# Zero products ahead of TensorE jobs, re-sorted side work and another split of the input products in a state-space and expert kernel on eight cores

## What was changed

In stage 0 zero products stand ahead of the bias turn, chunk 0's turn and the first convolution; a "fill" now writes into the bank of the job that follows it, after that bank is free. Five stand ahead of chunk 1's B turn, ten (256 columns) inside chunk 2's turn, and one ahead of each own unit. The near inputs go from 9 on TensorE, 3 on VectorE and 4 on GpSimd to 6, 6 and 4, the own inputs from 6 on TensorE and 10 on GpSimd to 4 and 12. The states are summed two units behind the scan instead of three. The side work is re-sorted: VectorE takes the statistics of chunk 3 and the constants ahead of chunk 1's convolution, and from ScalarE the copies of chunk 0's B, chunk 3's turn and chunk 3's u, from GpSimd one half of chunk 3's u; ScalarE takes the copy of chunk 3's B; GpSimd issues three of the four expert loads earlier and the last one later.

```diff
--- before.py
+++ after.py
@@ -36,15 +36,16 @@
 H_RING, P_RING = 3, 2
 
 
-PE_INPUT = {'near': (3, 4, 5, 6, 9, 10, 12, 13, 14), 'far': (0, 5, 7, 9, 10, 12, 13, 15), 'own': (1, 2, 3, 6, 8, 14)}
-DVE_INPUT = {'near': (0, 1, 15), 'far': (3, 4), 'own': ()}
-DIAG_ACT = {'near': (10, 13), 'far': (0,), 'own': (2, 3, 6)}
+PE_INPUT = {'near': (5, 6, 10, 13, 14, 15), 'far': (0, 5, 7, 9, 10, 12, 13, 15), 'own': (2, 11, 12, 15)}
+DVE_INPUT = {'near': (0, 1, 2, 3, 4, 8), 'far': (3, 4), 'own': ()}
+DIAG_ACT = {'near': (13, 14), 'far': (0,), 'own': (2,)}
 ACT_AHEAD = 1
-POOL_C = (0, 5, 11, 13)
+POOL_C = (1, 3, 11, 12)
 DIAG_AHEAD = 2
-C_AHEAD, SUM_LAG, WEIGH_LAG, POOL_LAG = 0, 3, 1, 3
-
-START_FILL, OWN_FILL, UNIT_FILL = 18, 8, 0
+C_AHEAD, SUM_LAG, WEIGH_LAG, POOL_LAG = 0, 2, 1, 3
+
+START_FILL, OWN_FILL, UNIT_FILL = 18, 8, 1
+TURN_FILL = (0, 0, 10, 0)
 LAST_FILL = (2, 0, 0)
 CHAIN_FILL = {"gated": 0, "xn2": 6, "second": 2, "route": 5}
 BATCHES = ((0, 0, 4), (1, 0, 1), (1, 1, 4), (2, 0, 4), (3, 0, 4))
@@ -54,74 +55,78 @@
 
 STEPS = {
     "pe": {
-        0: [("turn", 0, 0), ("fill", 0, 0), ("bias", 0, 0), ("head", 1, 0), ("fill", 0, 4), ("conv", 0, 1), ("turn", 1, 0),
-            ("z", 0, 0), ("z", 0, 1)],
-        1: [("br", 0, 0), ("turn", 2, 0), ("conv", 1, 1)],
-        2: [("bt", 0, 0), ("ut", 0, 0), ("z", 1, 0)],
-        3: [("conv", 2, 1)],
-        6: [("z", 1, 1)],
-        9: [("br", 1, 0), ("ut", 1, 0)],
-        11: [("bt", 1, 0), ("z", 2, 0)],
+        0: [("fill", 0, 3), ("bias", 0, 0), ("fill", 0, 9), ("turn", 0, 0), ("head", 1, 0), ("fill", 0, 6), ("conv", 0, 1)],
+        1: [("turn", 1, 0)],
+        2: [("z", 0, 0), ("z", 0, 1), ("br", 0, 0), ("bt", 0, 0), ("turn", 2, 0)],
+        3: [("conv", 1, 1)],
+        4: [("ut", 0, 0), ("z", 1, 0), ("conv", 2, 1)],
+        5: [("z", 1, 1)],
+        8: [("br", 1, 0)],
+        10: [("ut", 1, 0), ("fill", 0, 5), ("bt", 1, 0)],
+        12: [("z", 2, 0)],
         13: [("z", 2, 1)],
-        14: [("br", 2, 0), ("bt", 2, 0), ("ut", 2, 0)],
-        15: [("turn", 3, 0)],
-        21: [("conv", 3, 0)],
-        22: [("conv", 3, 1)],
-        24: [("gate", 3, 0)],
-        25: [("gate", 3, 1), ("z", 3, 0)],
-        29: [("z", 3, 1)],
-        33: [("br", 3, 0)],
+        14: [("br", 2, 0)],
+        15: [("bt", 2, 0), ("ut", 2, 0)],
+        16: [("turn", 3, 0)],
+        18: [("conv", 3, 0)],
+        20: [("conv", 3, 1)],
+        21: [("gate", 3, 0)],
+        24: [("gate", 3, 1)],
+        26: [("z", 3, 0)],
+        28: [("z", 3, 1)],
+        32: [("br", 3, 0)],
         39: [("bt", 3, 0)],
-        45: [("ut", 3, 0)],
+        44: [("ut", 3, 0)],
     },
     "act": {
-        0: [("std", 0, 0), ("std", 1, 0), ("norm", 0, 0), ("std", 2, 0), ("turn", 0, 0), ("decays", 0, 0), ("bias", 0, 0),
-            ("silu", 0, 0), ("silu", 0, 1), ("std", 3, 0), ("turn", 1, 0), ("soft", 0, 0), ("soft", 0, 1), ("norm", 2, 0)],
-        1: [("norm", 2, 1), ("turn", 2, 0), ("silu", 1, 0)],
-        2: [("silu", 1, 1), ("silu", 2, 0), ("bt", 0, 0)],
-        3: [("soft", 1, 0)],
-        4: [("silu", 2, 1)],
-        7: [("soft", 1, 1)],
-        9: [("std", 4, 0), ("br", 1, 0)],
+        0: [("std", 0, 0), ("std", 1, 0), ("bias", 0, 0), ("norm", 0, 0), ("std", 2, 0), ("decays", 0, 0), ("turn", 0, 0),
+            ("silu", 0, 0), ("silu", 0, 1), ("std", 3, 0), ("soft", 0, 0), ("turn", 1, 0), ("norm", 2, 0), ("soft", 0, 1)],
+        1: [("norm", 2, 1), ("turn", 2, 0)],
+        2: [("std", 4, 0), ("silu", 1, 0)],
+        3: [("silu", 1, 1), ("silu", 2, 0)],
+        4: [("soft", 1, 0)],
+        5: [("silu", 2, 1)],
+        6: [("soft", 1, 1)],
+        9: [("br", 1, 0)],
         10: [("ut", 1, 0)],
-        12: [("norm", 3, 1)],
         13: [("soft", 2, 0), ("soft", 2, 1)],
-        14: [("br", 2, 0), ("bt", 2, 0)],
-        17: [("turn", 3, 0)],
-        23: [("silu", 3, 0), ("silu", 3, 1)],
-        24: [("gate", 3, 0)],
-        25: [("soft", 3, 0)],
+        14: [("br", 2, 0)],
+        15: [("bt", 2, 0), ("norm", 3, 1)],
+        23: [("silu", 3, 0), ("silu", 3, 1), ("gate", 3, 0)],
         27: [("gate", 3, 1)],
-        30: [("soft", 3, 1)],
-        34: [("sigm", 3, 0), ("br", 3, 0), ("part", 3, 0)],
-        38: [("part", 3, 1)],
-        48: [("part", 3, 2), ("ut", 3, 0)],
+        30: [("soft", 3, 0)],
+        31: [("soft", 3, 1)],
+        39: [("br", 3, 0)],
+        40: [("sigm", 3, 0), ("bt", 3, 0), ("part", 3, 0)],
+        48: [("part", 3, 1)],
+        51: [("part", 3, 2)],
     },
     "dve": {
-        0: [("stats", 0, 0), ("stats", 1, 0), ("shift", 0, 0), ("bias", 0, 0), ("shift", 1, 0), ("norm", 0, 1), ("norm", 1, 0),
-            ("stats", 2, 0), ("head", 1, 0), ("conv", 0, 0), ("shift", 2, 0), ("norm", 1, 1), ("stats", 3, 0), ("delta", 0, 0),
-            ("R", 0, 0), ("shift", 3, 0), ("br", 0, 0), ("delta", 0, 1), ("R", 0, 1), ("conv", 1, 0)],
+        0: [("stats", 0, 0), ("shift", 0, 0), ("bias", 0, 0), ("stats", 1, 0), ("norm", 0, 1), ("shift", 1, 0), ("norm", 1, 0),
+            ("stats", 2, 0), ("head", 1, 0), ("shift", 2, 0), ("norm", 1, 1), ("conv", 0, 0), ("stats", 3, 0), ("delta", 0, 0),
+            ("shift", 3, 0), ("R", 0, 0), ("br", 0, 0), ("delta", 0, 1), ("R", 0, 1), ("bt", 0, 0), ("stats", 4, 0),
+            ("const", 0, 0), ("conv", 1, 0)],
         1: [("conv", 2, 0), ("ut", 0, 0)],
-        3: [("delta", 1, 0), ("R", 1, 0)],
-        6: [("stats", 4, 0), ("delta", 1, 1)],
-        8: [("shift", 4, 0)],
-        10: [("bt", 1, 0), ("halo", 3, 0), ("const", 0, 0)],
-        11: [("R", 1, 1)],
-        13: [("delta", 2, 0), ("delta", 2, 1)],
-        14: [("R", 2, 0), ("R", 2, 1), ("norm", 3, 0), ("ut", 2, 0)],
+        2: [("delta", 1, 0)],
+        5: [("delta", 1, 1)],
+        9: [("R", 1, 0), ("bt", 1, 0)],
+        12: [("delta", 2, 0), ("R", 1, 1), ("delta", 2, 1)],
+        14: [("R", 2, 0), ("R", 2, 1), ("shift", 4, 0), ("halo", 3, 0), ("norm", 3, 0), ("ut", 2, 0)],
+        15: [("turn", 3, 0)],
         30: [("delta", 3, 0), ("delta", 3, 1)],
-        42: [("bt", 3, 0)],
+        41: [("u", 3, 1)],
+        47: [("ut", 3, 0)],
     },
     "pool": {
-        1: [("u", 0, 0), ("u", 0, 1)],
-        4: [("experts", 0, 0), ("u", 1, 0)],
-        5: [("experts", 0, 1)],
-        9: [("experts", 0, 2)],
-        11: [("u", 1, 1)],
-        16: [("experts", 0, 3), ("u", 2, 0)],
-        18: [("u", 2, 1)],
-        35: [("u", 3, 0), ("u", 3, 1), ("rest", 3, 0)],
-        47: [("rest", 3, 1)],
+        2: [("experts", 0, 0), ("experts", 0, 1)],
+        3: [("u", 0, 0), ("u", 0, 1)],
+        6: [("u", 1, 0), ("experts", 0, 2)],
+        7: [("u", 1, 1)],
+        18: [("u", 2, 0), ("u", 2, 1)],
+        43: [("u", 3, 0)],
+        45: [("rest", 3, 0)],
+        50: [("rest", 3, 1)],
+        56: [("experts", 0, 3)],
     },
 }
 
@@ -474,8 +479,6 @@
                     "bt": (bt_copied[c], 1), "ut": (ut_copied[c], 1)}[step]
 
         pe_jobs = [job for q in sorted(STEPS["pe"]) for job in STEPS["pe"][q] if job[0] != "fill"]
-        quiet = [job[0] for job in STEPS["pe"][0]]
-        assert "fill" not in quiet[quiet.index("conv"):] and all(job[0] != "fill" for q in STEPS["pe"] if q for job in STEPS["pe"][q])
 
         def place_free(pe, *job):
 
@@ -1284,10 +1287,17 @@
             def transpose(o, i, one):
                 return t.matmul(o, i, one, start=True, stop=True, is_transpose=True, skip_group_check=True)
 
+            def fill(bank, count, start=True):
+
+                for _ in range(count):
+                    t.matmul(bank, still[:], still[:, 0:1].broadcast_to([P, bank.shape[1]]), start=start, stop=start, skip_group_check=True)
+
             def turn(c):
                 place_free(pe, "turn", c, 0)
                 dst = result("turn", c, 0)
                 for k in range(1 if c == HEAD else 0, KT):
+                    if k == 2:
+                        fill(dst[:, 0, k * P:], TURN_FILL[c])
                     pe.wait_ge(*normed_tile(c, k))
                     for h in range(DH):
                         last = transpose(dst[:, h, k * P:(k + 1) * P], xn[:, c % 2, k, h * P:(h + 1) * P], ident[:])
@@ -1434,18 +1444,15 @@
                                             start=(n == 0 and h == 0), stop=False, skip_group_check=True)
                     last.then_inc(y_summed, 1)
 
-            def fill(bank, count, start=True):
-
-                for _ in range(count):
-                    t.matmul(bank, still[:], still[:, 0:1].broadcast_to([P, CH]), start=start, stop=start, skip_group_check=True)
-
             pe.wait_ge(still_made, 1)
             fill(banks[:, 7], START_FILL)
             pe.wait_ge(ident_made, 2)
             for q, (part, n, h) in enumerate(units):
-                for step, c, i in STEPS["pe"].get(q, ()):
+                jobs = STEPS["pe"].get(q, ())
+                for k, (step, c, i) in enumerate(jobs):
                     if step == "fill":
-                        fill(banks[:, 7], i)
```

(2 more changed lines are left out.)

## The computation

```python
x = L0_attn_x                                   # (2, 2048, 256) float32
x = x + _L0_attn_ref(_layernorm(x), ...)        # selective state space, D = 256, STATE = 16, CONV = 4
x = x + _L0_ffn_ref(_layernorm(x), ...)         # 8 experts, top 2, and a shared expert

def _ssm_forward(x, ...):
    xc = silu(causal_conv(x, conv_w) + conv_b)
    delta = softplus(xc @ Wd.T + bd)
    Bm, Cm = xc @ Wb.T, xc @ Wc.T
    A = -exp(log_a)
    def step(h, inputs):                        # over the tokens of a sequence
        h = exp(A * dt) * h + dt * xt * bt      # (b, d, n)
        return h, einsum('bdn,bn->bd', h, ct)
    y = scan(step)
    return (y * sigmoid(x @ Wg.T + bg)) @ Wo.T + bo
```

## The kernel as it stood

| | before |
|---|---|
| time, median of 3 runs | 248.17 us (248.06 to 249.7) |
| time of the profiled execution | 245.97 us, slowest core's span 244.2 us |
| busy PE, DVE, ACT, POOL | 206.8, 187.7, 151.3, 106.2 us |
| mean granted clock of the cores | 0.964 to 0.979 |
| chain that ended last | PE 54%, DVE 19%, issue 10%, ACT 7%, DMA 4%, POOL 3% |
| last near unit, last far unit, first own scan (core 0) | 87.2, 140.3, 140.53 us |
| one unit's input on TensorE (16 products, L1407) | 1.95 us |
| one near unit's input on VectorE (L1106), on GpSimd (L640) | 1.22, 2.36 us |

### One profiled run, no edit

The page is one execution under the profiler, slowest core; times in us unless marked ns, Lnnn a source line. Parts: engine busy times, 40 slices in busy tenths (PEclk is TensorE's granted clock), DMA queues, the critical chain, the costliest instruction groups (busy, mean ns, idle before and its releaser), DMA issues.

```text
span 244.2 us, 3349 instructions; the slowest of 8 cores (238.8 to 244.2 us)
## 1 busy us (share of the span) xinstructions
PE 206.8 (85%) x1113; PEld 140.2 (57%) x1113; DVE 187.7 (77%) x339; ACT 151.3 (62%) x234; POOL 106.2 (43%) x77
## 2 busy tenths in 40 slices
PE   8589283999899798779979895986779999999994
PEld 3232131377575773267879774965657756465573
DVE  2885579447988993999598999999999765255754
ACT  2486568697995899778999986243442042362551
POOL 1103200869724078369999659079673001000000
PEclk9999869599999999999999999999999999999999
DMA  5900302169896376532361302301100000000002
GB/s 140 295 6 0 104 35 86 17 86 165 95 150 105 96 106 245 140 118 87 99 172 46 123 7 71 103 0 43 43 3 0 0 0 0 3 0 1 1 3 86
DMA packets 8257, 17.59 MB, mean 72 GB/s; under 512 B 1072, under 2 KB 3632, under 8 KB 8112
## 3 DMA queue, kind: packets, MB, share of 16 engines
q1 hardware_dynamic: 6656, 13.94, 20.5%
q0 software_dynamic: 1152, 3.15, 8.8%
q10 hardware_dynamic: 432, 0.29, 0.5%
HBM read 19.73 MB, written 0.79 MB: 84 GB/s over the span
## 4 chain that ended last, share of the span: by engine, by line
PE 54%; DVE 19%; issue 10%; ACT 7%; DMA 4%; POOL 3%; DVEq 0%; SPq 0%; POOLq 0%; ACTq 0%
PE banks L1407 15%; PE banks L1433 7%; PE banks L1327 5%; DVE xin L1132 5%; PE banks L1337 5%; PE banks L1568 4%; PE banks L1560 4%; DVE xn L1147 3%; DMA Bb<-bc_far 3%; DVE R L997 2%; POOL ring L637 2%; PE banks L1522 2%; PE banks L1515 2%; PE banks L1285 2%; DMA xin<-x 2%
## 5 line engine op out<-in xcount | busy, mean ns | idle before, releaser
L1407 PE MATMUL banks<-diag,uT 128*128 128x128 f32 x496 | 59.5, 277 | 6.1 <-DVE ring L1117 5.1
L1407 PEld LDWEIGHTS banks<-diag,uT 128*128 128x128 f32 x496 | 57.5, 192 | 12.4 <-issue 10.9
L1117 DVE SCALAR_TENSOR_TENSOR ring<-banks,ring 128x1024 f32<-128x1024 f32 x32 | 37.9, 1220 | 7.5 <-ACT ring L859 3.6
L637 POOL TENSOR_TENSOR ring<-u,Bb 128x1024 f32<-128x1024 f32 x12 | 28.4, 2382 | 14.2 <-DVE ring L1114 7.2
L1433 PE MATMUL banks<-xn,ident 128*128 128x256 f32 x128 | 30.1, 381 | 1.8 <-DVE xn L1147 1.6
L1433 PEld LDWEIGHTS banks<-xn,ident 128*128 128x128 f32 x128 | 24.1, 190 | 6.4 <-DVE xn L1147 2.4
L863 ACT ACTIVATE banks<-delta_own,negA 128x512 f32<-128x512 f32 x20 | 13.0, 683 | 23.0 <-DVE xin L1132 23.0
L1114 DVE SCALAR_TENSOR_TENSOR ring<-banks,ring 128x512 f32<-128x512 f32 x32 | 20.5, 682 | 6.3 <-PE banks L1407 3.8
L590 POOL TENSOR_SCALAR_AFFINE_SELECT diag<-BT 128x512 f32<-128x512 f32 (+1 forms) x17 | 14.8, 878 | 20.4 <-ACT BT L773 15.6
L640 POOL TENSOR_TENSOR ring<-u_own,Bb 128x1024 f32<-128x1024 f32 x10 | 23.4, 2356 | 0.0
L1132 DVE TENSOR_TENSOR_SCAN xin<-banks,h_first,ring 128x512 f32<-128x512 f32 (+1 forms) x20 | 23.3, 1211 | 0.0
(11 more groups left out here) (166 smaller groups left out, 348.2 us busy)
## 6 DMA issues: line engine op xcount, KB each, us to landing
Bb<-bc_far SPq DMA_DIRECT2D x8, 512.0 KB, 3.9
wuT<-w_up POOLq DMA_DIRECT2D x4, 384.0 KB, 8.8
wdT<-w_down POOLq DMA_DIRECT2D x4, 384.0 KB, 10.6
Bb<-bc_own SPq DMA_DIRECT2D x3, 512.0 KB, 3.7
xpT<-w_tail SPq DMA_DIRECT2D x1, 1032.0 KB, 9.2
xin<-x SPq DMA_DIRECT2D x2, 512.0 KB, 8.2
Bb<-bc_near SPq DMA_DIRECT2D x2, 512.0 KB, 4.3
Cb<-bc_own SPq DMA_DIRECT2D x4, 256.0 KB, 4.7
```

Of the source, the lines that this page charges most:

```text
L637: g.tensor_tensor(sum_in_sbuf(q), u[:, h, a:b], row, ALU.mult).then_inc(input_pool, 1)
L1117: last = v.scalar_tensor_tensor(out=drop, in0=keep, scalar=1.0, in1=drop, op0=ALU.mult, op1=ALU.mult, accum_out=acc[:, 1, h, n:n + 1])
L1407: last = t.matmul(sum_in_psum(q)[:, col:col + P], uT[:, a // P + k, i * P:(i + 1) * P], diag[:, d % DIAGS, k * P:(k + 1) * P], start=True, ...
```

## On the chip

Run time went up by 1.3%.

The change made the kernel slower: 251.12 us (median, 250.25 to 253.04) against 248.12 us; ratio 1.0133, 95% interval 1.0086 to 1.0179. The forecast was 243.7 us. The profiled execution took 250.71 us; its slowest core, core 4, spans 249.0 us. Some runs further down fell into a slower state of the chip, in which the cores of one die run longer at a lower clock, and the times given leave them out.

What follows compares the result with a forecast made beforehand. Limits: hand-offs between TensorE, ScalarE and VectorE up to 82 us, ScalarE at the far pass's start, VectorE in the own pass. 0.5 - 2.5 - 1.5 - 1 = -4.5 us takes 248.17 to about 243.7 us, range 239.5 to 248.

Steps and rivals of the forecast that it cites:

- the own pass, "0 us": Own pass: two inputs go from TensorE to GpSimd, VectorE's scans and weighings stay and fill the pass; 0 us.
- The zero products, forecast at -2.5 us: First stages: zero products bridge TensorE's short idle gaps at a lowered clock; 2 to 3 us back, counted as -2.5 us.
- the forecast was 0.5: First stages: zero products ahead of chunk 0's turn may delay it by 0.5 us.
- The near and far passes, forecast at -2.5 us: Near pass: new split and moved side work cut VectorE's waits, -1.5 us; far pass: ScalarE's relief cuts them, -1 us.
- The way to slower that I named: VectorE, with some 6 us more before the own pass, and GpSimd fall behind; 251 us; slower given 0.10.

## Afterwards

### Why the prediction was wrong

The main cause of the slowdown is a stalled addition on VectorE between the far and the own pass. The sum of the final states, h_first, 32 columns wide, took 0.19 us before and 4.8 us after the change on every core, because GpSimd ran two input products of 2.3 us one behind the other just then. With one added wait, that lets GpSimd start those two products only after the addition, the changed kernel took 245.66 instead of 251.12 us, 1.1% less than the kernel before (interval 0.3 to 1.9%), and the addition 0.2 us. With only the second product held back the addition took 2.5 us on six of the eight cores, and the kernel 247.01 us (one run).

- **The step that failed: the own pass, "0 us".** I moved two own inputs to GpSimd and counted GpSimd's time and VectorE's time, each for itself. What the new split does is an order: before, GpSimd's queue came from state 0's input to the weighing of state 0, which waits for the first scan, so GpSimd stood still when the far pass ended. After, states 0, 1, 3 and 4 are all inputs for GpSimd and the first weighing is that of state 1, so GpSimd has two products that are free to run at that very moment. h_first reads two operands from SBUF, as GpSimd's products do, and waited for both. Term forecast 0, measured +4.6 us for the addition and +1.25 for the pass behind it. Put alone into the kernel before, this own split took 254.97 us: the addition 1.9 us and the pass behind it 62.62 instead of 56.99, with TensorE's sums at the lower clock for part of it. In the whole change, which also has a zero product per unit and a shorter lag of the sums, that pass took 58.24 us. So 0 us was wrong for the pass itself too.

  The Trainium skill, page "SBUF — State Buffer", section "SBUF: two separate sides", says that a VectorE instruction with two SBUF inputs and a GpSimd instruction that reads SBUF need the same pair of ports, that whichever starts first has it for its whole length, and that the other "fully blocks". This trace agrees that the addition blocked: 4.8 us for work of 0.19 us, ended 0.05 us after GpSimd's second product. That it stood through two products in a row is what was measured here. By that page I would have had to look at what stands in GpSimd's queue at each VectorE instruction with two SBUF operands; h_first was never looked at, since at 0.19 us it seemed to cost nothing.

- **What hangs on it.** On the slowest core TensorE, idle for 3.7 us until the scans freed the next buffers, made its first own input at the lower clock (3.75 us instead of 1.95; clock 0.77 between 137 and 152 us, full before), and VectorE then waited 0.55 us for it. The stretch from h_first to the second normalisation grew by 1.25 us. With the stall taken away by the added wait it still took 57.98 us (median) against 56.99, so about 1 us of this belongs to the new own pass itself and not to the stall: 57.6 us on the four cores where the clock then stayed full from 137 to 152 us, 58.4 to 58.8 on the four where it was 0.89.

- **The zero products, forecast at -2.5 us: mis-sized.** I read the gain from core 0, where the projection at 43 us took 3.78 us before. It took 3.67 to 3.78 us on five of the cores, but 1.98 already on the other three; after the change it took 1.98 us on one and 3.31 to 3.78 on seven. The granted clock from 24 to 54 us was 0.72 to 0.83 over the cores before, 0.77 to 0.89 after, and the second convolution stayed slow. At the start the first convolution began 1.5 us later (13.99 against 12.49 us, medians) and the first near reduction came 1.2 us later; the forecast was 0.5, for the zero products. The delay comes with the new order and not with the zero products: with the added wait the first convolution begins at 13.67 us with the zero products of the first stages and at 13.73 without them. Which job of the order delays it was not settled. The zero products are needed all the same: without them, and with the added wait, the first convolution fell to the lower clock (5.5 to 6.74 us instead of 3.67) and the kernel took 249.4 instead of 245.66 us. That only keeps what the kernel before, with four of them ahead of that convolution, had.

- **The near and far passes, forecast at -2.5 us: right in kind, and larger.** VectorE's waits for TensorE's inputs went from 3.8 to 0.3 us, those for ScalarE's copy from 4.4 to 1.2, those for its decays in the far pass from 3.6 to 1.0. The near pass became 2.4 us shorter (49.15 to 46.73 us by the medians) and the far pass 1.4 us (52.62 to 51.21). Most of this is the new split's and the re-sorted side work's, as forecast: without the zero products of the first stages, and with the added wait, the near pass took 47.48 us and the far pass 50.85. Up to h_first the change gained 2.6 us, where the forecast was 4.5 in all.

- **The tail.** On five of eight cores the shared expert's first products took 5.3 to 5.4 us after the change, against 3.68 on all cores before; on the other three 3.68. That is the 1.7 us of the last stage. With only the second product held back it shows on none; with both held back it shows on four, 5.4 to 6.7 us, though the stall is gone there, so it does not hang on the stall alone. Why the clock falls there was not settled.

- **The way to slower that I named** had nearly the right time, 251 us, by luck, as it had not the mechanism: I had GpSimd fall behind with twelve own inputs. It ran ahead, and that was the harm.

### What to carry to other kernels

When work moves to GpSimd, look at when it will run, not only at how much it is: list the VectorE instructions with two SBUF operands on the critical chain, however short, and make sure that GpSimd has nothing free to run when they come; one wait at the right place gave back 5.5 us here. The stall here stood in no view of waits: it is a duration that is too long for its shape, and the chain that ended last lists it as h_first with 2% of the span. So compare durations by shape between two traces before looking at idle times.

### What the runs showed of the hardware

An addition of 32 columns with two SBUF operands waited through two GpSimd products in a row, 4.8 us, though by its start in the trace, 137.64 us, it stood ready before the first of them began at 137.76; another GpSimd instruction ran until 137.79. With the own split alone in the kernel before it passed behind the product in which it came, 1.9 us, while GpSimd's next product followed without a pause. What decides at the boundary between two GpSimd instructions stays open. The same happens at other places and in both directions: an input product on VectorE that takes 1.22 us alone takes 2.02 us when it starts inside a GpSimd product, and GpSimd's selection behind it takes 1.62 us instead of 0.63 (timelines of the changed kernel):

```profile
57.86 2.35 POOL L643 TENSOR_TENSOR ring<-u,Bb 128x1024 f32<-128x1024 f32 x1
60.17 1.62 POOL L593 TENSOR_SCALAR_AFFINE_SELECT diag<-BT 128x512 f32<-128x512 f32 x1
```
```profile
59.28 2.02 DVE L1109 TENSOR_TENSOR ring<-u,Bb 128x1024 f32<-128x1024 f32 x1
```

VectorE's reductions and scans with one operand in PSUM show no such delay beside the same GpSimd products (0.69 and 1.26 us in either case).
